# Token tiles loaded through GpSimd's queue as bf16, with four buffers instead of two

### What is the reference?

```python
def attn(h, Wq, Wk_down, Wv_down, Wk_up, Wv_up, Wo):    # 32 heads, 8 KV heads, D = 128
    q  = h @ Wq.T
    kc = h @ Wk_down.T              # 256 columns
    vc = h @ Wv_down.T              # 256 columns
    lat = concat per head of (kc, vc)
    k_cmp, v_cmp = split(lat, 2)
    k, v = k_cmp @ Wk_up.T, v_cmp @ Wv_up.T
    return causal_softmax_attention(q, k, v) @ Wo.T
def ffn(x, base_W, gate_W, lora_A, lora_B):
    return x @ base_W.T + top2_gated_lora(x)
x = x + layernorm(attn(layernorm(x)))
x = x + layernorm(ffn(layernorm(x)))
```

### What does the change do?

The f32 tile buffers XAa and XAb (16 KB per partition each) become four bf16 buffers of 8 KB at the same addresses. The loads are issued by GpSimd, which casts them in the DMA, and wait for the apply that last read the buffer; each has its semaphore. UTM keeps two buffers. The same is done for the own tokens in stage 2. One wait of GpSimd, ahead of a later reload of the tokens, loses the semaphore of the tile buffer.

```diff
-    XAa = A("XAa", [128, 4096], F32, O_XU)
-    XAb = A("XAb", [128, 4096], F32, O_Q)
+    XA = A("XA", [128, 2 * 4096], BF16, O_XU)
+    XA2 = A("XA2", [128, 2 * 4096], BF16, O_Q)
...
-    free_xa = [(0, 0), (0, 0)]
+    free_xa = [(0, 0), (0, 0), (0, 0), (0, 0)]
+
+    def xa_tile(pb):
+        t = XA if pb < 2 else XA2
+        return t[:, (pb % 2) * 4096:(pb % 2 + 1) * 4096]
...
         for t4 in range(4):
-            pb = (ub * 4 + t4) % 2
+            pb = t4
+            pl = (ub * 4 + t4) % 2
             sv, vv = free_xa[pb]
-            W(SYN, (sS, sv), (vS, vv))
+            W(GPS, (sS, sv))
             src = Xr[t4 * 128:(t4 + 1) * 128, ub, :]
-            xab = XAa if pb == 0 else XAb
-            xm = sXA[pb].inc(SYN.dma_start(out=xab[:], in_=src), 16)
-            xt = xab[:]
-            ut = UTM[:, pb * 4096:(pb + 1) * 4096]
+            xm = sXA[pb].inc(GPS.dma_start(out=xa_tile(pb), in_=src), 16)
+            xt = xa_tile(pb)
+            ut = UTM[:, pl * 4096:(pl + 1) * 4096]
...
         for tt in range(4):
-            pb = tt % 2
+            pb = tt
+            pl = tt % 2
             sv, vv = free_xa[pb]
-            W(SYN, (sS, sv), (vS, vv), (tS, kv_free_t), *xu_extra, *ostg_all)
+            W(GPS, (sS, sv), (tS, kv_free_t), *xu_extra, *ostg_all)
             src = XOWN[xbase + tt * 128: xbase + (tt + 1) * 128, :]
-            xab = XAa if pb == 0 else XAb
-            xm = sXA[pb].inc(SYN.dma_start(out=xab[:], in_=src), 16)
+            xm = sXA[pb].inc(GPS.dma_start(out=xa_tile(pb), in_=src), 16)
...
-        W(GPS, (vS, x1_free), (sS, free_xa[1][0]), *x1_pa)
+        W(GPS, (vS, x1_free), *x1_pa)
```

More of the change, by code:

```diff
@@ L141, in build @@
     gS = Sem(nc, "gS")
-    sXA = [Sem(nc, "sXA0"), Sem(nc, "sXA1")]
+    sXA = [Sem(nc, "sXA0"), Sem(nc, "sXA1"), Sem(nc, "sXA2"), Sem(nc, "sXA3")]
     sWPs = [Sem(nc, "sWP0"), Sem(nc, "sWP1")]
@@ L218, in tr_u @@
         return sTU[pb].inc(SYN.dma_start(out=ap, in_=utile, transpose=True), 16)
-    all_dma_sems = [sXA[0], sXA[1], sWPs[0], sWPs[1], sWPh[0], sWPh[1],
+    all_dma_sems = [sXA[0], sXA[1], sXA[2], sXA[3], sWPs[0], sWPs[1], sWPh[0], sWPh[1],
                     sTU[0], sTU[1], sTH[0], sTH[1],
@@ L260, in build @@
         for t4 in range(4):
-            pb = (ub * 4 + t4) % 2
+            pb = t4
+            pl = (ub * 4 + t4) % 2
             sv, vv = free_xa[pb]
-            W(SYN, (sS, sv), (vS, vv))
+            W(GPS, (sS, sv))
             src = Xr[t4 * 128:(t4 + 1) * 128, ub, :]
-            xab = XAa if pb == 0 else XAb
-            xm = sXA[pb].inc(SYN.dma_start(out=xab[:], in_=src), 16)
-            xt = xab[:]
-            ut = UTM[:, pb * 4096:(pb + 1) * 4096]
+            xm = sXA[pb].inc(GPS.dma_start(out=xa_tile(pb), in_=src), 16)
+            xt = xa_tile(pb)
+            ut = UTM[:, pl * 4096:(pl + 1) * 4096]
             ap_mark, red_mark = ln_stats_apply(
-                xt, ut, pb,
+                xt, ut, pl,
                 waits_v=[(sXA[pb], xm)],
-                waits_s=[(sXA[pb], xm), (sTU[pb], utm_free[pb])])
+                waits_s=[(sXA[pb], xm), (sTU[pl], utm_free[pl])])
             free_xa[pb] = (ap_mark, red_mark)
@@ L275, in build @@
             tr_u(ubuf, 512, t4 * 128, ut,
-                 [(sS, ap_mark), (tS, ufma_pa[ub % 2]), (vS, ufma_free_v)], pb)
-            utm_free[pb] = sTU[pb].v
+                 [(sS, ap_mark), (tS, ufma_pa[ub % 2]), (vS, ufma_free_v)], pl)
+            utm_free[pl] = sTU[pl].v
         tp_all = [(sTU[0], sTU[0].v), (sTU[1], sTU[1].v)]
@@ L323, in build @@
         for tt in range(4):
-            pb = tt % 2
+            pb = tt
+            pl = tt % 2
             sv, vv = free_xa[pb]
-            W(SYN, (sS, sv), (vS, vv), (tS, kv_free_t), *xu_extra, *ostg_all)
+            W(GPS, (sS, sv), (tS, kv_free_t), *xu_extra, *ostg_all)
             src = XOWN[xbase + tt * 128: xbase + (tt + 1) * 128, :]
-            xab = XAa if pb == 0 else XAb
-            xm = sXA[pb].inc(SYN.dma_start(out=xab[:], in_=src), 16)
-            xt = xab[:]
-            ut = UTM[:, pb * 4096:(pb + 1) * 4096]
+            xm = sXA[pb].inc(GPS.dma_start(out=xa_tile(pb), in_=src), 16)
+            xt = xa_tile(pb)
+            ut = UTM[:, pl * 4096:(pl + 1) * 4096]
             ap_mark, red_mark = ln_stats_apply(
-                xt, ut, pb,
+                xt, ut, pl,
                 waits_v=[(sXA[pb], xm)],
-                waits_s=[(sXA[pb], xm), (sTU[pb], utm_free[pb])] + xu_extra)
+                waits_s=[(sXA[pb], xm), (sTU[pl], utm_free[pl])] + xu_extra)
             free_xa[pb] = (ap_mark, red_mark)
             tr_u(UFMA, 512, tt * 128, ut,
-                 [(sS, ap_mark), (tS, ufma_free_t), (vS, ufma_free_v)], pb)
-            utm_free[pb] = sTU[pb].v
+                 [(sS, ap_mark), (tS, ufma_free_t), (vS, ufma_free_v)], pl)
+            utm_free[pl] = sTU[pl].v
         tp_all = [(sTU[0], sTU[0].v), (sTU[1], sTU[1].v)]
```

### What does the profiler show before the change?

The page is one execution under the profiler, slowest core; times in us unless marked ns, Lnnn a source line. Parts: engine busy times, 40 slices in busy tenths (PEclk is TensorE's granted clock), DMA queues, the critical chain, the costliest instruction groups (busy, mean ns, idle before and its releaser), DMA issues.

```text
span 5440.7 us, 37045 instructions; the slowest of 8 cores (5391.9 to 5440.7 us)
## 1 busy us (share of the span) xinstructions
PE 3048.7 (56%) x13056; PEld 1201.1 (22%) x13056; DVE 1526.8 (28%) x2250; ACT 1029.8 (19%) x977; POOL 139.2 (3%) x190
## 2 busy tenths in 40 slices
PE   0202112021020288889894594297999899894594
PEld 0101000000010133223342242142333233341242
DVE  0101101011010110566503103102666666504103
ACT  0100001000010100445301101101555445302001
POOL 0000000000000100000000000000000000000000
PEclk9856556565565689999997697598999999997697
DMA  9799798998989645200162364455000000262364
GB/s 125 133 128 127 139 118 140 141 116 145 123 133 131 143 138 139 41 1 1 35 174 75 94 171 134 135 155 116 1 1 1 1 1 1 44 171 77 86 170 137
DMA packets 640433, 536.16 MB, mean 99 GB/s; under 512 B 417520, under 2 KB 626416, under 8 KB 626944
## 3 DMA queue, kind: packets, MB, share of 16 engines
q0 software_dynamic: 148800, 155.69, 25.4%
q1 hardware_dynamic: 491456, 378.12, 25.0%
HBM read 604.93 MB, written 121.63 MB: 134 GB/s over the span
## 4 chain that ended last, share of the span: by engine, by line
PE 51%; SPq 16%; DMA 14%; DVE 8%; ACT 6%; issue 3%; DVEq 2%; POOLq 0%; ACTq 0%; POOL 0%
SPq L218 16%; PE psz L442 7%; PE pss L477 6%; DVE BSTAT L194 5%; PE psb L351 4%; PE psb L736 4%; PE psa L565 4%; PE psb L565 4%; PE psa L351 4%; PE psa L736 4%; PE psb L449 3%; PE psa L449 3%; DMA XAb<-X 3%; ACT UTM L210 3%; DMA WPb<-WKVD 2%
## 5 line engine op out<-in xcount | busy, mean ns | idle before, releaser
L288 PE MATMUL psa<-UFMA,WPa 128*128 128x512 bf16 x512 | 147.8, 460 | 1540.3 <-DMA UFMA<-UTM 1483.7
L485 ACT ACTIVATE PTD<-pss 128x1024 bf16<-128x1024 f32 x768 | 740.7, 1021 | 659.7 <-PE pss L477 659.6
L491 DVE TENSOR_TENSOR PTD<-PTD,M 128x2048 bf16<-128x2048 bf16 x384 | 470.3, 1225 | 420.1 <-ACT PTD L485 420.1
L477 PE MATMUL pss<-QFM,KFM 128*128 128x512 bf16 x1536 | 403.6, 380 | 68.5 <-ACT PTD L485 45.8
L288 PEld LDWEIGHTS psa<-UFMA,WPa 128*128 128x128 bf16 x512 | 57.3, 114 | 1630.3 <-issue 1597.3
L194 DVE BATCH_NORM_STATS2 BSTAT<-XAb 128x6 f32<-128x512 f32 x160 | 96.9, 678 | 1119.2 <-DMA XAb<-X 1049.6
L442 PE MATMUL psz<-PTD,E 128*16 128x512 bf16 x1536 | 396.2, 380 | 0.2 <-DVE ACC L464 0.2
L206 ACT ACTIVATE STAT<-STAT 128x1 f32<-128x1 f32 x64 | 13.0, 203 | 1966.7 <-DVEq L204 1966.7
L351 PE MATMUL psa<-UFMA,WPa 128*128 128x512 bf16 x1024 | 231.2, 385 | 269.4 <-DMA WPa<-WQB 266.8
L736 PE MATMUL psa<-QFM,WPa 128*128 128x512 bf16 x1024 | 231.3, 385 | 28.9 <-DMA WPa<-BWBMB 28.1
L565 PE MATMUL psa<-QFM,WPa 128*128 128x512 bf16 x1024 | 230.4, 384 | 4.7 <-DVE QFM L515 2.2
(11 more groups left out here) (116 smaller groups left out, 2468.1 us busy)
## 6 DMA issues: line engine op xcount, KB each, us to landing
BWBMB<-BWBM POOLq DMA_DIRECT2D x32, 1088.0 KB, 85.8
XAa<-X SPq DMA_DIRECT2D x16, 2048.0 KB, 8.1
WQB<-WQ POOLq DMA_DIRECT2D x32, 1024.0 KB, 65.2
XAb<-X SPq DMA_DIRECT2D x16, 2048.0 KB, 10.5
WOB<-WO POOLq DMA_DIRECT2D x32, 1024.0 KB, 75.4
WPa<-WKVD POOLq DMA_DIRECT2D x16, 1024.0 KB, 70.8
WPb<-WKVD POOLq DMA_DIRECT2D x16, 1024.0 KB, 71.3
OUT<-OSTG SPq DMA_DIRECT2D x16, 1024.0 KB, 4.0
```

Source lines behind the costliest of these rows:

```text
L288: ins = TEN.matmul(PSab[pp][:], WP[wp][:, c * 128:(c + 1) * 128], ubuf[:, c * 512:(c + 1) * 512], start=(c == 0), stop=(c == 31))
L477: ins = TEN.matmul(PSS[:, kt * 512:(kt + 1) * 512], KFM[:, kv4 * 512 + kt * 128: kv4 * 512 + (kt + 1) * 128], QFM[:, h * 512:(h + 1) * 512 ...
L485: ins = SCA.activation(PTD[:, ptp * 2048 + hf2 * 1024: ptp * 2048 + (hf2 + 1) * 1024], PSS[:, hf2 * 1024:(hf2 + 1) * 1024], AF.Exp, scale= ...
L491: pm = vS.inc(VEC.tensor_tensor(PTD[:, ptp * 2048:(ptp + 1) * 2048], PTD[:, ptp * 2048:(ptp + 1) * 2048], M01[:], AL.mult))
```

### What were the times without the change?

| what | us |
|---|---|
| median of 3 runs | 5563.09 |
| lowest and highest | 5431.24, 5825.12 |
| profiled execution | 5441.88 |
| its span, slowest core | 5440.7 |
| spans of the cores | 5391.9 to 5440.7 |

### What was predicted before the run?

The prediction took DMA transfers to pace stage 1. Eight rounds giving about 100 us and own tiles twice 25 made 150 us off 5440, so 5290 us, with a range of 5190 to 5450.

### Faster or slower?

Faster: a run takes 4.7% less time than it did.

The changed kernel takes 5199.23 us (median of 10 runs, 5173.63 to 5574.79) against 5513.2 us before (10 runs, 5431.24 to 5825.12). The ratio is 0.9534, with a 95% interval of 0.9497 to 0.9571: 4.7% less. The profiled executions took 5174.55 us, against 5441.88 before.

The account below looks back on a forecast made before the run.

Parts of the forecast that it names:

- Direction: Whole kernel: faster, 5290 us from 5440; chances 0.53 faster by over 2%, 0.37 within 2%, 0.10 slower.
- the sum: Whole kernel: about 100 us from eight stage 1 rounds and twice 25 at own tiles, 150 us off 5440.
- Transfers set the pace: Stage 1, eight rounds: two DMA queues keep their engines 90.6% busy together; twelve conversions take 114 us, about 9.5 each.
- The first transpose still waits for the queue: Stage 1 round: the first transpose still comes out only when the queue is empty, 169 us into the round.
- the cost of one load in the queue: Stage 1 round: a tile load costs 9 us, like a conversion per byte read; four are 4 x 9.
- What follows: Stage 1 round, after the first transpose's release: three more transposes with normalisations about 24 us, two matmul groups 18.
- The round that was read as typical: Stage 1 before the change: one round from 679.13 to 902.10, 223 us, forecast to become 211, 12 less.
- the own tiles, 25 us sooner at each block: Before each query projection: four own tiles at 23 us each in series; prefetched they come about 25 us sooner, twice.
- The way to the other side: Stage 1: a tile's cast costs 19 us instead of 9, round 251 us, kernel about 5615; chance of slower 0.10.

### Why was the prediction right, and where its sizes were off?

The main cause: stage 1 is paced by its transfers, and before the change three of a round's four token tiles were loaded one after the other when the burst of weight conversions was over, each load followed by its own normalisation and transpose. The change puts these loads inside the burst. A round falls from 226.2 to 206.0 us, stage 1 by 173 us, and the same removal of a serial chain of loads gives 92 us at the core's own tiles; together 265 of the 267 us between the profiled spans. At the own tiles 60 of the 92 us need the four buffers: with two, all else kept, rounds stayed at 207 us and these 60 were lost.

- **Direction: right; the range held by a little luck.** 5290 us was forecast with a range of 5190 to 5450. The median of 5199 lies 9 us inside its lower end, but the sum had started from the profiled execution of 5440 us, and the profiled execution after took 5174.55, 15 us below that end. The forecast gain of 150 us was too small by about 115: the profiled spans are 267 apart.
- **Transfers set the pace: right.** With four of a round's twelve conversions moved out of stage 1, the round fell from 206 to 167 us, by 39, close to four times the 9.5 us per conversion that the forecast had read (114 us for twelve).
- **The first transpose still waits for the queue: right.** It waited 93 us before (twelve conversions in front), 121 after (twelve conversions and the later loads), 82 with eight conversions and the later loads. The forecast gave no reason for it. The traces show one: while it waits, the two queues send as many packets each, 206 and 206 in 40 us before, 681 and 681 in 90 us after, and a packet of the transpose has some 250 bytes where one of the other queue has 16 to 22 KB on the mean. So the transpose is held back as long as the large packets last; this is read from the counts, and no run changed the size of the packets. The Trainium skill, "DMA: Bandwidth & Descriptors", section "Queues, rings and completion order", says that a DMA engine takes turns between its queues a whole packet at a time; the equal counts agree with that.
- **The term that was mis-sized in the round: the cost of one load in the queue.** It was put at 9 us, 36 for a round's four, because a conversion reads as many bytes in 9.5 us. The four lengthened the burst by 27 us, from 114 to 141, some 7 each. The weight load ahead of the burst took 15.3 us where 18.5 had been added. So from the issue of that weight load to the release of the first transpose it took 157 us instead of the 169 forecast. What follows took 46 instead of 42, since the second transpose, which shares the engines with two weight loads, needs 18.8 us to land where an undisturbed one needs 5.6. The round that was read as typical, 223 us, was also 3 shorter than the mean. On the mean a round became 20 us shorter and not 12, and the first 32.
- **The other mis-sized term: the own tiles, 25 us sooner at each block.** They came 39 and 53 us sooner. The forecast had not worked out what paces them once they are prefetched. In the second block it is VectorE's statistics, 6.24 us per tile, where a tile took 24 in series: 3 x (24.0 - 6.24) = 53, which that block shows in full. In the first the transposes still wait behind other transfers, 18.6 us in the chain.
- **The way to the other side, a cast that costs the queue twice a conversion, did not come.** With the loads left in f32, in four buffers and the same queue, the kernel took 5150.73 and 5183.08 us, the same as with the cast, and the tiles came 34.2 us apart. The cast cost nothing that shows in these times, and brought nothing but room.
- **What isn't needed for the gain: GpSimd's queue.** With the loads in f32 on SyncE's queue, four buffers, issued together ahead of a round's transposes, the kernel took 5064.78 us, less than the changed kernel's 5174.55. With bf16 loads on GpSimd and two buffers it took 5244.69, with rounds of 207 us; 60 of the 70 us lost lie at the own tiles, where the third load has to wait for the first buffer.

### What carries over to other kernels?

When the transfer engines set the pace, look for the stretch of a round in which they have only one small transfer at a time, a load that waits for the transpose of the tile before it, and issue those loads before the long burst instead of behind it. Which engine issues them, and whether they cast, mattered far less here than when they were issued. A load in a queue of large copies is delayed by all that is ahead of it (here the fourth tile of a round was issued at 822 us and landed at 943), and here a transpose on the other queue waited until the large copies had ended. Copies moved to another place can hold up what follows there: moving the copies elsewhere shortened stage 1 by 311 us, and 120 us of waiting came up at a drain of the engine that had issued them.

### What did the runs show of the hardware that was not expected?

- A tile load of 2 MB of f32 costs the queue the same when it is written as 2 MB of f32 or as 1 MB of bf16 (34.2 and 34.4 us per tile with three conversions). Yet a conversion that reads 2 MB and writes 1 MB from DRAM to DRAM takes about 9.7 us (39 for four), and a load that reads 2 MB and writes 1 MB into SBUF some 7. The bytes alone don't set the cost, and neither does the destination alone: a weight load, which also reads 2 MB and writes 1 MB into SBUF, took 12.90 us in the kernel before with no conversion ahead of it, and a tile load through the same queue 7.94 in the kernel after. The weight load moves in packets of some 250 bytes; which difference counts was not tried.
- A drain of GpSimd took 119.81 us when conversions that GpSimd had issued 230 us before were still under way, and 5.77 us without them; it ended some 4 us after the last two of them had landed. The traces agree with a drain that waits for the engine's transfers, and no run tried it alone.
- bf16 input made neither VectorE's statistics faster (676 ns per 512 elements in both kernels) nor ScalarE's apply (3799 ns per 4096 in both).
